# A recurrent mixture-of-experts block: order of routing, down products, shared silu and gating within the chunks of the recurrence

## The diff under test

The route of the second group's 24 tiles is cut into two batches of 12, put into chunks 9 and 11 instead of one batch in chunk 10, and the steps behind it are moved by a chunk or within one. On TensorE the down products of the chunk before stand at the end of a chunk, except in the last. On ScalarE the silu of the shared expert, and on VectorE its gating, stand between the two halves of the recurrence. The exponentials of chunk 6 come before a transpose copy. Chunk 14 is normalised by VectorE. ScalarE runs one exponential into an unused tile at chunk 11.

```diff
--- before.py
+++ after.py
@@ -100,7 +100,7 @@
         return sum(WIDTHS[:n])
 
     assert SLOTS % 4 == 0 and FULL_TILES * P <= len(TILES[0]) * P - LINES * (P - 1)
-    BATCHES = [(0, 20), (20, 36), (36, 40), (40, 64)]
+    BATCHES = [(0, 20), (20, 36), (36, 40), (40, 52), (52, 64)]
     PARTS = [[(0, 8), (8, 24), (24, 40)], [(0, 12), (12, 24)]]
 
     x_tiles = x.rearrange("(c t p) d -> c p t d", p=P, t=TT)
@@ -127,6 +127,7 @@
         tables = sb("tables", [P, 2], I32)
         eps = sb("eps", [P, TT])
         minus_half = sb("minus_half", [P, TT])
+        unused = sb("unused", [P, TT])
         minus_one = sb("minus_one", [P, TT])
 
         arena = sb("arena", [P, OWN_LINES * LINE + NT * ROW])
@@ -240,6 +241,7 @@
         block = ctx.enter_context(nc.Block())
 
         CONSTS = 19
+        BY_VECTOR = 14
         OFF_HG, OFF_S = E, E + 4 * P
         UPS = [OFF_HG + 2 * P, OFF_HG, OFF_HG + 3 * P, OFF_HG + P, OFF_S, OFF_S + P]
 
@@ -428,6 +430,8 @@
                 act.wait_ge(s_xin[c], 16)
                 act.wait_ge(s_rstd, c + 1)
                 act.wait_ge(s_nb, c + 1)
+                if c == 15:
+                    act.wait_ge(s_norm, c)
                 if c >= XN:
                     act.wait_ge(s_xt, c - XN + 1)
                 for t in range(TT):
@@ -478,6 +482,9 @@
                 nc.scalar.activation(lg[:, t.start:t.stop], lg[:, t.start:t.stop], ACT.Exp)
                 nc.scalar.activation(p01[:, 1, t.start:t.stop], p01[:, 1, t.start:t.stop], ACT.Exp).then_inc(s_exp, 1)
 
+            def load_exponential():
+                nc.scalar.activation(unused[:, :], minus_half[:, :], ACT.Exp)
+
             def normalise_slots(n):
                 act.wait_ge(s_xg[n % RX], 16 * (n // RX + 1))
                 if n >= 2:
@@ -521,21 +528,24 @@
                 rec_in(i, 0)
                 for c in read(i)[:-1]:
                     copy_xT(c)
+                shared_silu(i)
                 rec_in(i, 1)
+                if i == 6:
+                    exponentials(0)
                 for c in read(i)[-1:]:
                     copy_xT(c)
-                if i == 6:
-                    exponentials(0)
                 if i == 12:
                     exponentials(1)
                 if i == NCH - 1:
                     copy_down(i - 1)
                     normalise_slots(0)
-                shared_silu(i)
                 if 1 <= i < NCH - 1:
                     copy_down(i - 1)
+                if i == 11:
+                    load_exponential()
                 for c in read(i + 1):
-                    normalise(c)
+                    if c != BY_VECTOR:
+                        normalise(c)
             copy_slot_xT(0)
             for n in range(1, 3):
                 normalise_slots(n)
@@ -578,7 +588,12 @@
                 dve.wait_ge(s_rstd, c + 1)
                 nc.vector.scalar_tensor_tensor(out=rows[:, :, NBIAS], in0=meanvar[:, c, :, 0], scalar=-1.0,
                                                in1=rows[:, :, RSTD], op0=ALU.mult, op1=ALU.mult).then_inc(s_nb, 1)
+                normalise_rows(c)
+
+            def normalise_rows(c):
                 dve.wait_ge(s_nb, c + 1)
+                if c > HEAD:
+                    dve.wait_ge(s_norm, c)
                 if c >= XN:
                     dve.wait_ge(s_xt, c - XN + 1)
                 for t in range(TT):
@@ -888,16 +903,24 @@
                     shift_logits(0)
                 if i == 6:
                     count_keys(0)
-                if i == 10:
-                    route_top(3)
-                    route_second(3)
-                if i == 11:
+                if i in (9, 11):
+                    route_top((i - 3) // 2)
+                    route_second((i - 3) // 2)
+                if i == 9:
+                    copy_logits(LATE_LOGITS)
+                if i == 12:
                     shift_logits(1)
                     route_keys(1)
-                if i == 12:
+                if i == 13:
                     count_keys(1)
-                if i == 13:
+                    probabilities(1)
+                    late_weights()
+                if i == 14:
                     key_bases(1)
+                    positions(1, 0)
+                if i == 15:
+                    positions(1, 1)
+                    tile_keys(0)
                 for c in STATS.get(i, []):
                     ln_stats(c)
                 rec_scan(i, 0)
@@ -905,6 +928,7 @@
                     ln_stats(HEAD + 1)
                 if i == 5:
                     route_keys(0)
+                shared_gated(i)
                 rec_scan(i, 1)
                 if i == 0:
                     ln_stats(HEAD + 2)
@@ -913,18 +937,10 @@
                 if i == 6:
                     key_bases(0)
                     probabilities(0)
-                shared_gated(i)
                 if i in (6, 7, 9):
                     positions(0, (i - 5) // 2 if i > 7 else i - 6)
-                if i == 8:
-                    copy_logits(LATE_LOGITS)
-                if i == 12:
-                    tile_keys(0)
-                    probabilities(1)
-                if 13 <= i <= 14:
-                    positions(1, i - 13)
-                if i == 13:
-                    late_weights()
+                if i == 6:
+                    normalise_rows(14)
             tile_keys(1)
             for n in range(PAIRS):
                 block_gated(n)
@@ -1085,8 +1101,6 @@
             transpose_x(0)
             for i in range(NCH):
                 up(i, 0)
-                if i == 13:
-                    prefix(1, 0)
                 up(i, 1)
                 if i == 0:
                     logits([0])
@@ -1094,15 +1108,15 @@
                     transpose_x(c)
                 up(i, 2)
                 up(i, 3)
-                if i >= 1:
+                if i == NCH - 1:
                     rec_down(i - 1)
                     shared_down(i - 1)
                 for c in read(i)[-1:]:
                     transpose_x(c)
                 if i == 6:
                     prefix(0, 0)
-                if i == 14:
-                    prefix(1, 1)
+                if i == 13:
+                    prefix(1, 0)
                 if i == NCH - 1:
                     load_keys(0)
                 up(i, 4)
@@ -1115,6 +1129,11 @@
                     logits(LATE_LOGITS)
                 if i == 9:
                     prefix(0, 2)
+                if i == 14:
+                    prefix(1, 1)
+                if 1 <= i < NCH - 1:
+                    rec_down(i - 1)
+                    shared_down(i - 1)
             rec_down(NCH - 1)
             slot_transpose(0)
             shared_down(NCH - 1)
```

## The program it belongs to

```python
xn = layernorm(x)
hidden, gate = split(xn @ W_hg)                        # 256 and 256 channels
# the scan in log space is h[t] = sigmoid(-gate) * h[t-1] + sigmoid(gate) * (relu(hidden) + 0.5)
s = h @ W_out
shared = (silu(xf @ Sg) * (xf @ Su)) @ Sd              # xf: xn as 8192 tokens x 128
probs = softmax(xf @ Wr)                               # 16 experts
topk_p, topk_i = top_k(probs, 2)
routed = sum over the two chosen experts e of p_e * ((silu(xf @ Wg[e]) * (xf @ Wu[e])) @ Wd[e])
out = x + s * silu(routed + shared)
```

## Where the time went without the edit

| what | value |
| --- | --- |
| median of 3 runs | 319.03 us (318.66 to 319.12) |
| the profiled execution's own time | 317.33 us |
| its span in the trace | 315.6 us |
| TensorE matmul busy | 295.0 us, 93% of the span |
| VectorE busy | 250.8 us, 79% |
| ScalarE busy | 237.7 us, 75% |
| GpSimd busy | 200.3 us, 63% |
| mean granted TensorE clock | 0.978 |
| share of TensorE in the chain that ended last | 86% |
| table loads of ScalarE for the exponentials of chunk 6 and the silu after them | 1.28 us each |
| wait of TensorE for that silu | 1.15 us |

### One profiled run, no edit

How to read it: one execution, slowest core, us unless ns; L and a number is a source line. 1 busy time by engine, 2 the same in 40 slices (tenths; PEclk the granted TensorE clock), 3 DMA queues, 4 the chain that set the end, 5 groups by cost and what they waited for, 6 DMA issues and landing times.

```text
span 315.6 us, 6068 instructions
## 1 busy us (share of the span) xinstructions
PE 295.0 (93%) x1537; PEld 200.0 (63%) x1537; DVE 250.8 (79%) x643; ACT 237.7 (75%) x517; POOL 200.3 (63%) x237
## 2 busy tenths in 40 slices
PE   7899999999899995999999999999999999999940
PEld 3567776777467663666674767676676767767620
DVE  6999998999786699879973777778777777877950
ACT  1679999997996775598777787877878788776730
POOL 7578876400288777884676777776666565665770
PEclk9999999999999998999999999999999999999985
DMA  7937999959237775333859848575555564332000
GB/s 228 303 79 326 403 409 446 417 219 433 91 128 218 281 236 177 127 143 123 290 185 273 281 140 278 161 248 153 190 147 192 148 184 133 95 79 79 20 0 0
DMA packets 28896, 63.62 MB, mean 202 GB/s; under 512 B 3845, under 2 KB 22800, under 8 KB 28096
## 3 DMA queue, kind: packets, MB, share of 16 engines
q1 hardware_dynamic: 21552, 45.45, 43.7%
q0 software_dynamic: 6752, 17.06, 14.4%
q10 hardware_dynamic: 560, 0.73, 0.7%
HBM read 29.32 MB, written 35.14 MB: 204 GB/s over the span
## 4 chain that ended last, share of the span: by engine, by line
PE 86%; DVE 5%; issue 2%; POOL 2%; ACT 2%; POOLq 0%; DVEq 0%; ACTq 0%
PE p_u L980 23%; PE p_u L1052 22%; PE p_s L1077 12%; PE p_s L991 9%; PE p_sh L1064 6%; PE p_lg L961 4%; PE p_sh L1000 4%; PE p_xt L1028 3%; PE p_xt L948 2%; DVE rec L600 0%; DVE prod L614 0%; POOLq L110 0%; ACT L465 0%; ACT L478 0%; DVE moved L630 0%
## 5 line engine op out<-in xcount | busy, mean ns | idle before, releaser
L385 POOL DMA_INDIRECT out<-arena x83 | 82.7, 997 | 41.1 <-DVE arena L870 23.7
L980 PE MATMUL p_u<-xT,w_front 128*128 128x512 f32 x192 | 89.2, 598 | 5.4 <-DVE prod L614 3.6
L379 POOL DMA_INDIRECT slots<-arena,pos x64 | 71.7, 1121 | 28.7 <-issue 16.8
L1052 PE MATMUL p_u<-arena,rec 128*128 x166 | 78.9, 594 | 0.0
L1077 PEld LDWEIGHTS p_s<-arena,rec 128*128 128x128 f32 x332 | 43.4, 191 | 23.6 <-issue 23.6
L980 PEld LDWEIGHTS p_u<-xT,w_front 128*128 128x128 f32 x192 | 33.7, 190 | 36.7 <-issue 35.2
L510 ACT ACTIVATE rec<-p_sh 128x512 f32<-128x512 f32 (+1 forms) x45 | 25.4, 564 | 30.0 <-PE p_sh L1064 29.9
L844 DVE TENSOR_TENSOR rec<-p_u,rec 128x512 f32<-128x512 f32 (+1 forms) x45 | 29.2, 649 | 22.8 <-ACT rec L503 22.7
L1077 PE MATMUL p_s<-arena,rec 128*128 x332 | 45.0, 277 | 1.3 <-ACT rec L510 1.2
L606 DVE TENSOR_TENSOR_SCAN rec<-rec 128x512 f32<-128x512 f32 x32 | 39.2, 1227 | 1.1
L1052 PEld LDWEIGHTS p_u<-arena,rec 128*128 128x128 f32 x166 | 28.0, 190 | 18.4 <-issue 18.3
(11 more groups left out here) (137 smaller groups left out, 436.5 us busy)
## 6 DMA issues: line engine op xcount, KB each, us to landing
slots<-arena SPq DMA_DIRECT2D x4, 4116.0 KB, 26.8
arena<-slots SPq DMA_DIRECT2D x38, 392.0 KB, 3.9
arena<-in_W_lines SPq DMA_DIRECT2D x2, 2304.0 KB, 10.6
arena<-in_x SPq DMA_DIRECT2D x15, 256.0 KB, 6.0
arena<-in_W_lines SPq DMA_DIRECT2D x8, 384.0 KB, 3.7
arena<-slots SPq DMA_DIRECT2D x7, 196.0 KB, 2.5
out<-arena POOLq DMA_INDIRECT x83, 2.5
slots<-arena,pos POOLq DMA_INDIRECT x64
```

Source lines behind the costliest of these rows:

```text
L379: pool.indirect_dma_start(slots, index, xrow[:, t], None).then_inc(s_disp[t % WINDOW], 16)
L385: pool.indirect_dma_start(out, index, xg[:, n % RX, h, X], None, bounds_check=T - 1, oob_is_err=False)\
L980: nc.tensor.matmul(p_u[:, n % 4], w_front[:, UPS[q]:UPS[q] + P], xT[:, c % XB], start=True, stop=True)\
L1052: last = nc.tensor.matmul(p_u[:, n % 2 * 2 + h], xsT[:, n % 2, h * P:(h + 1) * P], w_lines[:, bass.DynSlice(line_at[first_tile(n) + h], 4 ...
```

## Measured

The edit cost 17.1% of the run time.

| | before | changed |
| --- | --- | --- |
| median of 10 runs | 318.0 us (317.37 to 319.3) | 372.2 us (370.67 to 375.19) |
| ratio | | 1.1708, 95% interval 1.1673 to 1.1743 |
| span of the profiled execution | 315.6 us | 370.6 us |
| mean granted TensorE clock | 0.978 | 0.926 |
| TensorE in the chain that ended last | 86% | 70% |

The change makes the kernel 54 us slower; 345 us was forecast, between 333 and 356.

A forecast was written before the change was run, and what follows sets the result against it. The prediction took TensorE to bound the first half, with ScalarE almost as busy, so waits between them are paid in full; 319 + 25 + 4 - 5 + 2 gave 345 us, between 333 and 356.

The forecast's parts named there:

- TensorE and ScalarE would take turns instead of overlapping: Chunks 1 to 5: logits, down products and normalising follow one another, 15.6 us a chunk against 10.5 before.
- five such chunks cost 25 us: Chunks 1 to 5: at 15.6 us a chunk against 10.5, the first cheaper, the loss is 25 us.
- the stall of chunk 11: The 24-tile route in one piece makes TensorE stand 3.56 us, then its clock is low for a while.
- chunks 7 and 8 lose 4 us: Chunks 7 and 8, one normalisation each, the first behind VectorE's routing, lose 4 us more in the same way.
- the split route gains 5 us: Routing in halves, the first in VectorE's idle time, removes TensorE's 3.56 us stand and low clock, worth 5 us.
- nothing change after the recurrence: After the recurrence the change was to make no difference to the time.
- late down products cost nothing in the later chunks: Later chunks, where ScalarE has slack: down products at the chunk's end cost nothing.
- the early exponential costs 2 us: The early load of the exponential on ScalarE is undone by the next silu and costs 2 us.
- The strongest way to the other side: Chunks 1 to 5: normalising and copy-down still overlap TensorE's work, only gains are left, 314 us; faster given 0.06.

## Looking back

### Why the prediction missed the size

**The main cause.** With the silu of the shared expert between the two halves of the recurrence, ScalarE reaches its second transpose copy (the copy of a transposed chunk out of PSUM) only after TensorE's fifth up product, the silu and the second half. TensorE needs that copy for the router logits, and stands 2.47 us before them in chunks 0 to 5 and 8, after which it runs slowly. With this copy moved ahead of the silu, and nothing else, the changed kernel took 338.8 us instead of 372.2: 33 of the 54 us. The rest, about 20 us, is read from the traces. Most of it is a second loop in chunks 1 to 5: TensorE's down products now stand at the end of the chunk, ScalarE's copy of their result waits for them, and its normalisations come after that copy (13.3 us a chunk with the transpose copy moved, 10.5 before). The others are the wait for chunk 14's normalisation and the routing of the last chunks. With the old order of down products, silu and gating put back in chunks 0 to 8 alone, the kernel took 319.5 us, and 1.4 us were left.

**That TensorE and ScalarE would take turns instead of overlapping: right.** The forecast followed the loop from one chunk's down products to the next and found 15.6 us a chunk. The waits it implied, a little over 5 us, are there: 0.50, 1.88 and 2.47 us. In the trace the chunk that ran at full clock, with the gap filled by other products, took 16.0 us.

**That five such chunks cost 25 us: this is the step that failed.** They cost 36.5 us in the trace. The terms for TensorE, logits 1.7 us and down products 1.8 and 0.9, were taken from the kernel before, where TensorE in these chunks never stood still and had the full clock. After each gap of 2.47 us part of them ran at half speed: 16 down products that take 1.95 us took 2.99 to 3.76. From the start of the logits to the next chunk TensorE took 6.2 us four times and 7.8 once, against 4.57 at full clock: 9.8 us of the 11.5 that this term was short by, and 13.0 us with the 3.2 of chunk 0. The other 1.7 us are the loop itself, which was a little longer than forecast. Filling the gap before the logits with two products whose result is not used ended most of this and took 9.9 us off chunks 0 to 5 in the traced execution, while the waits for ScalarE's copies ended no sooner. Half speed is the lower of the clock's two levels, 1.2 and 2.4 GHz. The Trainium skill (TensorE: Matmul & The Clock Gate, What's actually happening) has the clock gate in one of two states, half or full, and in none between; the trace agrees, as 3.76 us is 1.93 times 1.95. The forecast had put a low clock down to the stall of chunk 11, where it was worth 1.7 us (3.41 and 1.26 us for down products that take 1.95 and 1.06), and gave it no place in the sum for the gaps that it had itself worked out. At the end of the span the kernel lagged 55 us where the sum had 26. Of the 29 missing, 11.5 are here, 4.1 in chunk 0, 7.0 in chunks 7 and 8 and 9.0 in the last chunks, less 2.4, as chunk 11 gained 0.4 more than forecast and the early exponential cost nothing.

**Chunk 0 was left out.** It has the same wait before its logits and lost 4.1 us. The late down products do not act there; the silu does: with late down products alone TensorE waited 0.19 us before these logits, with silu and gating moved alone 2.47. The forecast ascribed the loop mainly to the late down products, and so began it at chunk 1. With either part alone in the kernel before the time was 337.9 us (late down products) and 370.2 us (silu and gating): the silu's place was the dearer by far.

**That chunks 7 and 8 lose 4 us: right in kind, too small.** They lost 11.0. In chunk 7 TensorE waited 4.56 us for the normalisation on VectorE, behind key bases, probabilities and positions. With the old order put back in chunks 0 to 8 this wait was gone, though VectorE still normalised chunk 14: TensorE's down products then stood ahead of the transpose that needs it. Chunk 8 has the 2.47 us and the low clock again.

**That the split route gains 5 us: right.** Chunk 11 took 5.4 us less. But the forecast said nothing of where the routing went: the chunks 13 to 15 wait 0.92 us for key counts, 1.30 us for positions and 3.97 us for the last scan, and the last down products then run slowly. That is 6.7 us by the start of the last down products and 9.0 by the end of the span, where the forecast had nothing change after the recurrence. The wait of 3.97 us is again the silu's place: in chunk 15 the down products stand ahead of the fifth up product, silu waits 3.58 us for it, and the second half and its scan come after. So the trace has it; no run put the silu back in that chunk alone.

**That late down products cost nothing in the later chunks: right for chunks 9 and 10.** The kernel lagged 51.5 us before them and 51.4 behind them.

**That the early exponential costs 2 us: wrong by those 2 us.** Its table load was undone as forecast, as the timeline of ScalarE in chunk 12 shows: exponential, tanh without a load, and a load for the silu.

```profile
176.84 1.28 ACT L486 ACT_TABLE_LOAD   x1
178.13 0.20 ACT L486 ACTIVATE unused<-minus_half 128x4 f32<-128x4 f32 x1
178.24 0.58 ACT L454 ACTIVATE rec<-p_u 128x512 f32<-128x512 f32 x1
...
180.51 1.28 ACT L469 ACT_TABLE_LOAD   x1
```

The Trainium skill (ScalarE: Activation LUTs, Table sets: the hidden batching unit) puts exp and tanh into one set, and the rows agree. But chunks 11 and 12 have slack on ScalarE, and TensorE waited in neither for it.

**The strongest way to the other side** was that the overlap would survive and 314 us be left. It did not survive. Even with the old order back in chunks 0 to 8 the time was 319.5 us, as the waits of chunks 13 to 15 take back what the split route gives.

### What to carry to other kernels

When work is moved ahead on an in-order engine, look at what now stands behind it: here a 0.5 us copy, which another engine needed, was put behind an instruction that waits for that engine, and one copy in the right place was worth 33 us. Where a forecast finds gaps on TensorE, the work after them may run at the lower clock and needs a price there too, and taking out one gap of a loop while another stays may gain little. And the costs of two reorderings that close loops through the same engines need not add: here they were 52 and 20 us alone, and 54 with the rest of the change.

### What the runs showed of the hardware

A gap of 2.47 us before the logits, once a chunk, was followed by stretches at half clock, in which 16 down products took 3.0 to 3.8 us instead of 1.95. Gaps of 0.50, 1.88 and 0.20 us in every chunk, with late down products alone, were not: the granted clock of such a chunk was 1.00. But in that same execution a single gap of 1.45 us before the logits of chunk 8 was, with 3.58 us for the down products at a granted clock of 0.53. So the length of a gap alone did not decide it, and what did stays open. With the gap of 2.47 us kept, that of 1.88 shortened to 0.28 and that of 0.50 gone, the granted clock of a chunk fell from 0.90 to 0.80, so that less standing still in sum came with more low clock. How much comes back is not the same from one execution to the next: with the gap partly filled two executions took 359.7 and 367.0 us, at mean granted clocks of 0.963 and 0.940.
